# Quantised attention regrouped into 252 tiles of 128 (head, row) pairs, with two elementwise passes on GpSimd

### What does this kernel compute?

```python
y = x @ fq_weight(w_qkv).T + b_qkv
y, _ = fq_act(y)                       # 8 bit, scale from min and max of the whole tensor
q, k, v = split_heads(y)
attn = einsum('bhnd,bhmd->bhnm', q, k) * attn_scale
attn, s_attn = fq_act(attn)            # needs min and max of all scores first
x_int = attn / s_attn; x_int = x_int - x_int.max(-1); x_int = maximum(x_int, 30 * x0_int)
qq = floor(x_int / x0_int); r = x_int - x0_int * qq
exp_int = floor((r * (r + b_int) + c_int) * exp2(30 - qq))
sm = round(exp_int.sum(-1) / exp_int)
attn = exp2(-round_log2(sm))           # 0 from 2**16 on
o = einsum('bhnm,bhmd->bhnd', attn, v)
o, _ = fq_act(o)
o = o @ fq_weight(w_proj).T + b_proj
h = h + fq_act(o)[0]
```

### Which lines change?

A unit is one head of one image; eight units lie under each other in the 128 partitions as a block (12 blocks for 96 units). q is written block-diagonally: for unit i only its 16 partitions are kept, by a mask, and the rows of the eight units follow one another, 2664 rows padded to 2688, that is 21 tiles of 128. A score matmul then multiplies 128 rows of q with the block's k, 63 groups of four tiles. The attention output comes transposed, 16 channels per unit by 333 tokens, in PSUM over a whole block; its eviction takes the extrema along. So the output projection needs no transposes. The loops over images are unrolled. Of the softmax passes, the clamped halvings and the power of two go from VectorE to GpSimd, with more buffers; the last VectorE eviction of scores is taken in every group instead of every second. The residual is spread over ScalarE, GpSimd and VectorE by image.

```diff
+UH = 8
+BLOCKS = 3 * B // 2
+RT = 21
+ROWS = 128 * RT
+RTILES = BLOCKS * RT
+GROUPS = RTILES // 4
...
+def unit(c, i):
+
+    pair, part = divmod(c, 3)
+    return (2 * pair + part, i) if part < 2 else (2 * pair + i // 4, UH + i % 4)
+
+
+def pieces(n):
+
+    c, j = divmod(n, RT)
+    found = []
+    for i in range(UH):
+        first, last = max(T * i, 128 * j), min(T * i + T, 128 * j + 128)
+        if first < last:
+            found.append((c, i, first - 128 * j, last - 128 * j))
+    return found
...
+            "qpad": sb("q_pad", [128, BLOCKS, ROWS], F16),
+            "kint": sb("k_int", [128, BLOCKS, T], F16),
+            "v_all": sb("v_all", [TP, TILES, H1, 2 * D1], F16),
...
+    biases = a["bqk1"].rearrange("(r e) g -> g r e", e=32)
+    for at, g in ((0, 0), (64, 1), (128, 3), (192, 4), (256, 2), (320, 5)):
+        sp.dma_start(q["wqkT"][H2:H2 + 1, 0, at:at + 64].rearrange("o (r d) -> o r d", r=4),
+                     biases[g:g + 1, :, 0:D1], allow_slow_non_contiguous=True).then_inc(s["ld"], 16)
...
+                    for which in range(2):
+                        n = 6 * (u // 2) + 2 * (u % 2) + which
+                        o = P[:, bank(n), 0:T]
+                        for k in range(2):
+                            mm = projected(o, u, 128 * which, 128, k)
+                        mm.then_inc(s["mm"], 1)
+                    if u % 2 == 0:
+                        continue
+                    for which in range(2):
+                        n = 6 * (u // 2) + 4 + which
+                        at = bank(n)
+                        for k in range(2):
+                            for half in range(2):
+                                mm = projected(P[64 * half:64 * half + 64, at, 0:T], u - 1 + half, 256 + 64 * which, 64, k)
...
+            @block.gpsimd
+            def _(pool):
+                for c in range(BLOCKS):
+                    pool.wait_ge(s["key"], c + 1)
+                    if c >= 2:
+                        pool.wait_ge(s["mm"], (RT * (c - 1) - 1) // 4 + 1)
+                    first, second = kint[:, c, 0:KP], kint[:, c, T - KP:T]
+                    pool.tensor_tensor(pairs[:, c % 2, 0, :], first, second, ALU.add).then_inc(s["pair"], 1)
+                    pool.tensor_tensor(pairs[:, c % 2, 1, :], first, second, ALU.subtract).then_inc(s["pair"], 1)
+                    for i in range(UH):
+                        pool.tensor_scalar(qpad[:, c, T * i:T * i + T], i8[:, c % 2, 0, :], qy[:, 5:6], q["mask"][:, i:i + 1],
+                                           ALU.add, ALU.mult).then_inc(s["pad"], 1)
...
+            def _(pe):
+                for g in range(GROUPS):
+                    if g >= 2:
+                        pe.wait_ge(s["red"], 5 * (g - 1))
+                    for r in range(4):
+                        c, j = divmod(4 * g + r, RT)
+                        last = pieces(4 * g + r)[-1][1]
+                        pe.wait_ge(s["pair"], 2 * c + 2)
+                        pe.wait_ge(s["pad"], UH * c + last + 1)
+                        mm = pe.matmul(P[:, 4 * (g % 2) + r, 0:2 * KP], qpad[:, c, 128 * j:128 * j + 128],
+                                       pairs[:, c % 2, :, :].rearrange("p a k -> p (a k)"), start=True, stop=True)
+                    mm.then_inc(s["mm"], 1)
...
+                def output(c):
+
+                    dve.wait_ge(s["og"], c + 1)
+                    dve.tensor_tensor_reduce(out=oT[:, c, :], in0=P[:, 6 + c % 2, 0:T], in1=zeros[:, :],
+                                             scale=qa[:, 22:23], scalar=-3.0e38, op0=ALU.add, op1=ALU.max,
+                                             accum_out=ext[:, BLOCKS + c:BLOCKS + c + 1]).then_inc(s["ob"], 1)
+                    dve.wait_ge(s["ob"], 2 * c + 1)
+                    dve.tensor_reduce(ext[:, c:c + 1], oT[:, c, :], AX.X, ALU.min, negate=True).then_inc(s["ob"], 1)
...
+                for g in range(N + 3):
+                    if g < N:
+                        exponential(g)
+                    if g + 2 < N:
+                        halvings(g + 2)
+                    if 2 <= g < N + 2:
+                        turned(g - 2, 0)
+                        turned(g - 2, 1)
+                    if 1 <= g < N + 1:
+                        lifted_quotient(g - 1)
+                    if g + 2 < N:
+                        remainder(g + 2)
+                    if 1 <= g < N + 1:
+                        quotient_power(g - 1)
+                    if g + 3 < N:
+                        distances(g + 3)
+                    for c in range(BLOCKS):
+                        if g == (RT * (c + 1) - 1) // 4 + 3:
+                            output(c)
                 step.wait()
+                dve.wait_ge(s["ob"], 2 * BLOCKS)
+
+            @block.gpsimd
+            def _(pool):
+                def whole_halvings(g):
+                    pool.wait_ge(s["up"], g + 1)
+                    if g >= 2:
+                        pool.wait_ge(s["r"], g - 1)
+                        pool.wait_ge(s["pw"], g - 1)
+                    pool.tensor_scalar(whole[:, g % 2, :, :], up[:, g % 2, :, :], qa[:, 12:13], qa[:, 11:12],
+                                       ALU.min, ALU.mult).then_inc(s["whole"], 1)
+
+                def power(g):
+                    pool.wait_ge(s["r"], g + 1)
+                    if g >= 3:
+                        pool.wait_ge(s["e"], g - 2)
+                    pool.tensor_scalar(pw[:, g % 3, :, :].bitcast(U16), whole[:, g % 2, :, :], qa[:, 18:19],
+                                       qa[:, 19:20], ALU.mult, ALU.add).then_inc(s["pw"], 1)
+
+                for g in range(N):
+                    whole_halvings(g)
+                    power(g)
...
+                def scores(g):
+                    if g >= 1:
+                        pe.wait_ge(s["w"], g)
+                        pe.wait_ge(s["wv"], g)
+                    for hh in range(4):
+                        c, j = divmod(4 * g + hh, RT)
+                        mm = pe.matmul(P[:, hh, 0:T], qpad[:, c, 128 * j:128 * j + 128], kint[:, c, :],
+                                       start=True, stop=True)
+                    mm.then_inc(s["mm"], 1)
+
...
+                def values(g):
+                    pe.wait_ge(s["pt"], 2 * g + 2)
+                    for hh in range(4):
+                        for c, i, first, last in pieces(4 * g + hh):
+                            if i == 0 and first == 0 and c >= 2:
+                                pe.wait_ge(s["ob"], 2 * c - 2)
+                            b, head = unit(c, i)
+                            at = 128 * ((4 * g + hh) % RT) + first - T * i
+                            o = P[32 * (i // 2):32 * (i // 2) + 32, 6 + c % 2, at:at + last - first]
+                            for t in range(NT):
+                                mm = pe.matmul(o, q["v_all"][:, NT * b + t, head, :], pT[:, g % 2, NT * hh + t, first:last],
+                                               start=(i % 2 == 0 and at == 0 and t == 0),
+                                               stop=(i % 2 == 1 and at + last - first == T and t == NT - 1))
+                            if i == UH - 1 and at + last - first == T:
+                                mm.then_inc(s["og"], 1)
+                    pe.nop().then_inc(s["o"], 1)
+
...
+                def quantized(pair):
+                    if pair >= 2:
+                        dve.wait_ge(s["oq"], pair - 1)
+                    dve.tensor_scalar(o8[:, pair % 2, :, :], o[:, 3 * pair:3 * pair + 3, :], c[:, 1:2], c[:, 2:3],
+                                      ALU.mult, ALU.add).then_inc(s["o8"], 1)
...
+                for u in range(B):
+                    pair, half = divmod(u, 2)
+                    pe.wait_ge(s["oq"], pair + 1)
+                    if u >= 2:
+                        pe.wait_ge(s["y"], 2 * (u - 1))
+                    rows = slice(64 * half, 64 * half + 64)
+                    for t in range(NT):
+                        to = P[0:TP, 2 + 2 * (u % 2) + t // 2, C * (t % 2):C * (t % 2) + C]
+                        cut = slice(TP * t, TP * t + TP)
+                        pe.matmul(to, oq[:, pair % 2, half, cut], q["wpT"][:, 0, :], start=True, stop=False)
+                        mm = pe.matmul(to, oq[rows, pair % 2, 2, cut], q["wpT"][rows, 1, :], start=False, stop=True)
+                        if t >= 1:
+                            mm.then_inc(s["mm"], 1)
+        reset(nc, s)
     whole_tensor(nc, m, q, B, lambda dve, step: scale_steps(step, dve, c, q["red"]))
...
         with nc.Block() as block:
+            @block.scalar
+            def _(act):
+                act.wait_ge(m["s_const"], 16)
+                for u in range(B):
+                    at = slice(NT * u, NT * u + NT)
+                    act.activation(y8[:, at, :], yv[:, at, :], ACT.Identity, bias=c[0:TP, 2:3],
+                                   scale=c[0:TP, 1:2]).then_inc(s["y8"], 1)
+
+            @block.gpsimd
+            def _(pool):
```

(217 more changed lines are left out.)

648 lines of the change are left out of this document (201 added, 447 removed).

### Where does the old version spend its time?

How to read it: one execution, slowest core, us unless ns; L and a number is a source line. 1 busy time by engine, 2 the same in 40 slices (tenths; PEclk the granted TensorE clock), 3 DMA queues, 4 the chain that set the end, 5 groups by cost and what they waited for, 6 DMA issues and landing times. The chain is left out here.

```text
span 1575.9 us, 20191 instructions
## 1 busy us (share of the span) xinstructions
PE 904.3 (57%) x6380; PEld 627.9 (40%) x6380; DVE 951.9 (60%) x3040; ACT 716.7 (45%) x1264; POOL 98.5 (6%) x140
## 2 busy tenths in 40 slices
PE   1368787999998777422213444442444443315977
PEld 1235456744343565301102333342333332214856
DVE  6353333321111455489969999996999997762121
ACT  1012122210000033367729999996999993101222
POOL 6600000002122000011100000000000000000000
PEclk9589796558799788755555555555555555555989
DMA  8131000008998000000000000000000000005330
GB/s 284 49 128 54 0 0 0 2 1 332 411 412 357 2 1 0 0 1 1 1 0 1 1 1 1 1 1 2 1 1 1 1 1 1 1 0 115 98 77 22
DMA packets 32628, 92.99 MB, mean 59 GB/s; under 512 B 5955, under 2 KB 18301, under 8 KB 28430
## 3 DMA queue, kind: packets, MB, share of 16 engines
q1 hardware_dynamic: 22142, 60.70, 11.1%
q10 hardware_dynamic: 6800, 29.49, 4.7%
q0 software_dynamic: 3584, 1.56, 0.5%
HBM read 89.29 MB, written 2.05 MB: 58 GB/s over the span
## 5 line engine op out<-in xcount | busy, mean ns | idle before, releaser
L1620 PE MATMUL psum<-qk_int 32*111 32x333 f16 x288 | 38.4, 516 | 277.5 <-DVE w L1699 149.3
L1722 DVE SCALAR_TENSOR_TENSOR e<-e,qa,pw 111x333 f32<-111x333 f32 x288 | 145.0, 556 | 3.6 <-ACT e L1810 3.6
L1802 ACT ACTIVATE w<-psum,shc,qa 111x333 uint16<-111x333 f32 x252 | 137.1, 617 | 14.4 <-PE psum L1620 14.4
L1821 ACT ACTIVATE sm<-e,lsum 111x333 uint16<-111x333 f32 x288 | 141.3, 563 | 2.3
L1620 PEld LDWEIGHTS psum<-qk_int 32*111 32x111 f16 x288 | 14.5, 163 | 289.6 <-issue 259.8
L1810 ACT ACTIVATE e<-r,qa 111x1332 f32<-111x1332 uint16 x72 | 101.2, 1405 | 11.8 <-DVE r L1711 11.8
L1541 PE MATMUL psum<-k_pairs,qk_all 32*111 32x334 f16 x288 | 38.1, 515 | 114.6 <-DVE smin L1526 81.3
L1855 PE MATMUL psum<-ident,sf 111*111 111x111 f16 x864 | 97.5, 302 | 9.2 <-DVE sf L1740 9.2
L1869 PE MATMUL psum<-v_int,pT 111*111 111x16 f16 x864 | 92.9, 243 | 16.5 <-DVE pT L1749 16.5
L1869 PEld LDWEIGHTS psum<-v_int,pT 111*111 111x111 f16 x864 | 86.0, 210 | 36.2 <-DVE pT L1749 18.2
L1815 ACT ACTIVATE e<-e 111x1332 f32<-111x1332 f32 x72 | 93.4, 1298 | 0.0
(11 more groups left out here) (336 smaller groups left out, 2140.9 us busy)
## 6 DMA issues: line engine op xcount, KB each, us to landing
w1a<-in_w SPq DMA_DIRECT2D x20, 1152.0 KB, 13.2
w2a<-in_w ACTq DMA_DIRECT2D x16, 1152.0 KB, 18.2
w1c<-in_w SPq DMA_DIRECT2D x12, 1152.0 KB, 10.7
w2c<-in_w ACTq DMA_DIRECT2D x9, 1152.0 KB, 21.2
r_w<-in_W SPq DMA_DIRECT2D x16, 576.0 KB
w2a<-in_w SPq DMA_DIRECT2D x4, 1152.0 KB, 23.3
w2c<-in_w SPq DMA_DIRECT2D x3, 1152.0 KB, 12.3
out<-r_out SPq DMA_DIRECT2D x8, 249.8 KB
```

The lines of the kernel that those rows point to most:

```text
L1722: ins = dve.scalar_tensor_tensor(out=e[:, g % 2, hh, :], in0=e[:, g % 2, hh, :], scalar=qa[0:TP, 16:17], in1=pw[:, hh, :], op0=ALU.add, op ...
L1802: ins = act.activation(w[:, g % 2, hh, :], P[0:TP, hh, 0:T], ACT.Identity, bias=shc[:, 4 * g + hh:4 * g + hh + 1], scale=qa[0:TP, 4:5])
L1821: ins = act.activation(sm[:, g % 2, hh, :], e[:, g % 2, hh, :], ACT.Exp, scale=-1.0, bias=lsum[:, g % 2, hh:hh + 1])
```

### How long did it take before?

| what | value |
| --- | --- |
| median of the timed runs | 1589.14 us |
| the profiled execution's own time, its span | 1577.97 us, 1575.9 us |
| busy PE, DVE, ACT, POOL | 904.3, 951.9, 716.7, 98.5 us |
| score range pass, first matmul | 673.60 us |
| score range pass, starts of its groups apart | 1.78 us |
| softmax loop, first pass begins | 824.16 us |
| softmax loop, second pass begins | 1074.96 us |
| reduction of the output begins | 1322.96 us |
| last statistics behind the residual begin | 1402.92 us |

### What did the forecast say?

The prediction took VectorE and ScalarE as both full in the softmax loop. Terms of -76 (loop), -5, -15, -25 and +6 us summed to -115, giving 1474 us, range 1420 to 1535, faster at 0.93.

### Did it help?

The edit cost 6.6% of the run time.

The kernel after took 1700.03 us (median of ten runs, 1686.51 to 1713.27), beside 1592.47 us for the kernel before on the same chips: 1.066 times, 95% interval 1.062 to 1.071. The forecast was 1474 us. The profiled execution took 1710.43 us, with a span of 1708.6 us.

What follows compares the result with a forecast made beforehand.

Steps and rivals of the forecast that it cites:

- the price of a one-input pass on GpSimd: Softmax loop: one-input GpSimd passes over 1332 elements estimated at 1.4 to 2.8 us, from 1043 ns for two-input passes over 501.
- The group's time: Softmax loop: 6.5 us a group, 63 groups plus 12 us fill and drain, 422 us against 498, so -76 us.
- The rival that was named: Softmax loop: GpSimd needs 4 us a pass, 8.5 us a group; loop 548 us, kernel 1600 us; slower given 0.03.
- Two passes off VectorE as a gain: Softmax loop: VectorE gives two 615 ns passes to GpSimd and, with fuller transposes and extra evictions, needs about 5.9 us a group.
- The other terms: Outside the softmax loop: range pass -5, projection -15, behind the loop -25, added loads and first fills +6 us.
- The projection: q and k projection: drops from 12 to about 8 matmuls per image and loses its seam, -15 us.
- The range pass: Score range pass: nine groups of 1.78 us fewer, but four matmuls in series, about 1.1 us instead of 0.53; -5 us.
- Loads and first fills: Added loads and first fills of the changed kernel: +6 us.
- The part behind the loop: Behind the softmax loop: two 4.95 us reductions, transposes, a seam and the serial residual go, -25 us.
- The residual: Behind the softmax loop: the serial residual goes, counted within the -25 us there.
- the 422 us of the forecast: Softmax loop: 63 groups at 6.5 us plus 12 us of fill and drain, against 498 us before.

### Why was the prediction wrong?

**The main cause.** The change gave GpSimd a pass of 128 x 1332 elements whose first operation is a min. There it takes 4845 ns; VectorE took 615 ns. While it runs, VectorE cannot run its own next pass (the lifted quotient, sf from sm, which the change did not touch: 494 ns before, 4198 ns after). A group of the softmax loop became 10.16 us instead of about 6.4 us, and the loop 662.8 us instead of 499.4 us, though it had 63 groups instead of 72. With multiply and add in place of the min, at the same place on GpSimd, the pass took 1458 ns and the kernel 1495 us; with this one pass put back on VectorE the kernel took 1481 us, 0.930 of the kernel before. The change took 1700 us.

**The step that failed** was the price of a one-input pass on GpSimd, put at 1.4 to 2.8 us from a two-input pass of 501 elements (an add, 1043 ns). It was one price for two passes with different operations. For multiply and add it held: 1631 ns. For min and multiply the pass took 4845 ns, and even the min alone 3639 ns, beside 1454 ns for two multiplications. No row of before showed a min on GpSimd, and the range should have been wider for that. The Trainium skill, "GPSIMD Engine Reference", section "4.1 Engine selection", gives elementwise work on a tile to VectorE and calls one-input operations on GpSimd roughly line-rate. Here two multiplications took 1.09 ns an element and the min 2.73 ns, so no one rate holds for both.

**The group's time** was put at 6.5 us, with the remark that the engines may block each other. They do: of 10.16 us, 3.39 us went when the min was replaced by multiply and add. That the loss is no mere wait for the clamp's result was shown by taking the remainder a group later: that kernel took 1704 us, and the block moved to the exponential (VectorE's pass that multiplies e by the power of two: 4.25 us instead of 0.56 us). The Trainium skill, "SBUF — State Buffer", section "Who interferes with whom", says that a VectorE instruction in a two-port mode and a GpSimd instruction exclude each other for the whole instruction, that a VectorE instruction with two inputs from SBUF contends with a GpSimd instruction that reads SBUF, and that others do not. The traces agree in who is held up: the lifted quotient (one input) and the exponential (two) are, the eviction from PSUM beside the same clamp is not (two in 1.01 us, as with the clamp on VectorE, where one took 545 ns). In which mode the lifted quotient ran, no trace here shows.

**The rival that was named** was the right one: GpSimd at 4 us a pass, a group of 8.5 us, the kernel at 1600 us. It was given 3%, and it was priced too low; one pass was 4.8 us.

**Two passes off VectorE as a gain.** This was counted as 2 x 615 ns less. The cheap pass of the two, the power of two, was no gain either: on GpSimd it holds up the first exponential of the next group (1.22 us instead of 0.56 us), about what VectorE needs for the pass itself. With both passes put back the loop took 440.8 us and the kernel 1466 us, with the clamp alone put back 442.3 and 1481 us. With both back, at 6.6 us in most groups, VectorE is full all the same, and ScalarE has 91 of 100 us.

**The other terms** came out near the forecast in sum, about -43 us against -39. The projection was put at -15 us and gave -33: its q and k matmul instructions fell from 192 to 128, from 55.1 to 29.2 us of TensorE, and the seam went. The range pass was put at -5 and gave -4; its group went from 1.78 to 2.01 us with the four matmuls in series at 1.29 us, near the 1.1 us forecast. Loads and first fills were put at +6; the 4.5 us ahead of the first features are the part that shows. The part behind the loop was put at -25 and gave -10.6 us (-16 us with both passes back on VectorE). The residual, counted there as a gain, got slower: from its first rounding to the last statistics it took 27.2 us, spread over three engines, and 20.7 us before. GpSimd's pass there (subtract, then multiply, int8 to float32) took 2.28 us for each of eight images, and it began late; VectorE had done all eight in 2.68 us.

With both passes back on VectorE, the kernel has a span of 1458.4 us instead of 1575.9 us, so the forecast for the whole change, 1474 us, is about what the layout brings without the two passes on GpSimd. That is in part luck: its loop took 440.8 us and not the 422 us of the forecast, and the projection's larger saving made up for it.

### What carries over to other kernels?

A pass is moved to GpSimd with the price of its own operation, measured there: in this kernel one min on uint16 cost 2.5 times two multiplications, and the subtract and multiply of the residual, int8 to float32, 3.96 ns an element (2279 ns for 576), more than the min's 2.73; whether its types or its operations did that was not run apart. Count such a pass against VectorE too, for about all the time that it runs, if VectorE's neighbouring instructions read two operands from SBUF or, like the lifted quotient here, read and write SBUF with one: the full VectorE of this loop gained nothing from the 1.6 us pass and lost 3.4 us a group by the 4.8 us one, also where its result was needed a group later. What is long in a trace may be the victim: look at what ran on the other engine between its start and its end.

### What did the runs show of the hardware that was not expected?

GpSimd started late where its kind of work changes. Behind the softmax loop a reduction over the partitions follows; in the timeline of the kernel after it came 5.78 us after the instruction that releases it:

```profile
1466.96 0.18 DVE L1372 TENSOR_REDUCE red<-ext 128x2 f32<-128x24 f32 x1 [1.10 <-PEq L78]
1472.74 0.37 POOL L1381 PARTITION_ALL_REDUCE red<-red  x1 [23.84 <-issue]
...
1509.25 6.17 ACT L2019 ACTIVATE y<-yv,qo 111x576 int8<-111x576 f32 x8 [20.35 <-PEq L78]
1516.22 6.85 POOL L2027 TENSOR_SCALAR yv<-y,qo 111x576 f32<-111x576 int8 x3 [9.56 <-ACTq L2013]
1518.56 1.39 DVE L2036 TENSOR_TENSOR h<-h,yv 111x576 f32<-111x576 f32 x1 [10.30 <-POOL yv L2027]
```

It was 5.75 to 5.96 us in the kernel after and the five variants of it that keep an elementwise pass of GpSimd in the loop. With none there (both passes on VectorE), the same reduction came 0.28 us after:

```profile
1221.04 0.18 DVE L1372 TENSOR_REDUCE red<-ext 128x2 f32<-128x24 f32 x1 [1.11 <-PEq L78]
1221.32 0.36 POOL L1381 PARTITION_ALL_REDUCE red<-red  x1 [450.58 <-DVE red L1372]
```

In the residual, where an elementwise pass follows such a reduction, GpSimd begins at 1516.22, 7 us after ScalarE's first pass began, and VectorE stands idle for 10.30 us. The late reduction, 5.5 us, is about the difference between the -10.6 and the -16 us of the part behind the loop; what GpSimd does in that time no trace here shows, and no run took it apart.
